# Macaron block: q and k halves exchanged by a stream shuffle, edge-only masks, and new issue orders

**Trace summary.** How to read it: one execution, slowest core, us unless ns; L and a number is a source line. 1 busy time by engine, 2 the same in 40 slices (tenths; PEclk the granted TensorE clock), 3 DMA queues, 4 the chain that set the end, 5 groups by cost and what they waited for, 6 DMA issues and landing times.

```text
span 870.4 us, 30085 instructions
## 1 busy us (share of the span) xinstructions
PE 778.0 (89%) x12736; PEld 662.2 (76%) x12736; DVE 511.8 (59%) x1073; ACT 543.3 (62%) x944; POOL 417.0 (48%) x746
## 2 busy tenths in 40 slices
PE   2469889999999999999999999999999999887764
PEld 1357778887888888788878888887878788776553
DVE  5264747667574848566675848485666658262312
ACT  2255577677768676776767686766767675645232
POOL 5266254565456364545654464645555544522011
PEclk9788999999999999999999999999999999999877
DMA  4000100101010101001010101000010101000000
GB/s 145 12 21 8 23 6 18 23 16 26 4 37 3 26 14 21 19 18 24 15 26 2 39 3 25 16 20 20 16 25 3 27 2 26 3 12 17 2 12 13
DMA packets 55621, 17.15 MB, mean 20 GB/s; under 512 B 37696, under 2 KB 54848, under 8 KB 55488
## 3 DMA queue, kind: packets, MB, share of 16 engines
q1 hardware_dynamic: 55488, 15.22, 7.5%
HBM read 6.82 MB, written 4.19 MB: 13 GB/s over the span
## 4 chain that ended last, share of the span: by engine, by line
PE 46%; issue 22%; POOL 20%; DVE 7%; ACT 5%; POOLq 0%; DMA 0%; DVEq 0%; SPq 0%; ACTq 0%
PE D L609 7%; PE bo L588 6%; PE D L468 6%; PE D L518 6%; PE bx L576 5%; PE D L470 4%; PE D L469 4%; POOL hT_back L346 3%; PE bx L548 2%; POOL hT_attn L346 2%; ACT L457 2%; POOL rstd_u L331 2%; POOL rstd_attn L339 2%; POOL rstd_gelu L325 2%; ACT act L457 2%
## 5 line engine op out<-in xcount | busy, mean ns | idle before, releaser
L708 DVE TENSOR_REDUCE nm<-bx 128x8 f32<-128x512 f32 (+4 forms) x160 | 146.2, 964 | 38.2 <-PE bx L548 38.2
L440 ACT ACTIVATE pT<-bx 128x1872 f32<-128x1872 f32 x64 | 111.7, 1745 | 53.0 <-PE bx L576 52.8
L666 DVE SCALAR_TENSOR_TENSOR th<-th,D 128x512 f32<-128x512 f32 x96 | 65.3, 681 | 81.8 <-ACT th L423 81.7
L588 PE MATMUL bo<-pT,vblk 128*32 128x156 f32 (+4 forms) x2048 | 100.0, 273 | 0.0
L518 PE MATMUL D<-wdown,act 128*128 128x128 f32 x768 | 94.6, 281 | 5.6 <-DVE act L673 5.6
L518 PEld LDWEIGHTS D<-wdown,act 128*128 128x128 f32 x768 | 89.8, 195 | 10.1 <-DVE act L673 5.8
L698 DVE TENSOR_TENSOR rot<-D,fconst 128x512 f32<-128x512 f32 x64 | 42.6, 684 | 91.3 <-PE D L470 91.3
L588 PE MATMUL bo<-pT,fconst 128*32 128x156 f32 (+4 forms) x2048 | 94.2, 268 | 0.0
L346 POOL TENSOR_TENSOR hT_back<-full_back,hT_back 128x512 fp32r<-128x512 f32 x32 | 40.7, 1271 | 110.6 <-ACT hT_back L418 63.2
L423 ACT ACTIVATE th<-D 128x512 f32<-128x512 f32 x96 | 56.7, 590 | 58.5 <-PE D L470 57.1
L673 DVE TENSOR_TENSOR act<-th,D 128x512 f32<-128x512 f32 x96 | 65.7, 687 | 32.3 <-PE D L470 28.8
(11 more groups left out here) (131 smaller groups left out, 1726.5 us busy)
## 6 DMA issues: line engine op xcount, KB each, us to landing
x_in<-in_x SPq DMA_DIRECT2D x16, 256.0 KB, 2.9
vblk<-vn SPq DMA_DIRECT2D x256, 16.0 KB, 1.8
out_y<-x SPq DMA_DIRECT2D x16, 256.0 KB, 2.5
bconst<-in_bconst SPq DMA_DIRECT2D x1, 552.0 KB, 4.4
w<-in_w SPq DMA_DIRECT2D x2, 256.0 KB, 5.2
wqkv<-in_wqkv SPq DMA_DIRECT2D x1, 320.0 KB, 3.4
fconst<-in_fconst SPq DMA_DIRECT2D x1, 276.0 KB, 4.4
gate_i<-in_w_gate SPq DMA_DIRECT2D x1, 192.0 KB, 2.4
```

The costliest lines, as they stand in the source:

```text
L440: sc.activation(pT[w][:, :, at:at + wide], bxv[:, :, 0:wide], ACT.Exp, scale=HD ** -0.5).then_inc(exp_done.sem, 1)
L588: mm = pe.matmul(bo[rows_of(g), half * T + b * BLK:half * T + b * BLK + n], still, pT[w][:, g, at:at + n], start=(b == 0 and half == 0), s ...
L666: ve.scalar_tensor_tensor(t, t, 1.0, bd[BANK["gate", w, c]][:], ALU.add, ALU.mult).then_inc(sg_done[w].sem, 1)
L708: ins = ve.tensor_reduce(nm[w][:, run[0]:run[-1] + 1].rearrange("p b g -> p g b"), bxv[:, :, at:at + wide * len(run)].rearrange("p g (b c) ...
```

**Old kernel.**

- median of 3 executions: 872.25 us (870.07 to 872.36)
- profiled execution: time, span: 872.26 us, 870.4 us
- TensorE matmul busy: 778.0 us (89%), 12736 instructions
- TensorE weight load busy: 662.2 us (76%)
- ScalarE busy: 543.3 us (62%)
- VectorE busy: 511.8 us (59%)
- GpSimd busy: 417.0 us (48%)
- mean granted TensorE clock: 0.966 of full speed

**Reference program.**

```python
x = x + 0.5 * ffn(layernorm(x))              # silu(x Wg^T) * (x Wu^T), then Wd; HIDDEN 384
x = x + block(layernorm(x))
x = x + 0.5 * ffn(layernorm(x))

# block: 16 heads of 8 features, causal window of 125 tokens
h = _layernorm(x, norm1_w, norm1_b)
Q, K, V = (proj(wq), proj(wk), proj(wv))
Q = Q * cos + _rotate_half(Q) * sin          # rotate_half: concatenate([-x2, x1]) of the 8 features
K = K * cos + _rotate_half(K) * sin
mask = jnp.where((diff >= 0) & (diff < WINDOW), 0.0, -jnp.inf)
scores = jnp.einsum('bhtd,bhsd->bhts', Q, K) / scale + mask[None, None]
attn_out = jnp.einsum('bhts,bhsd->bhtd', softmax(scores), V)
x = x + jnp.einsum('btd,ed->bte', attn_out, wo) * ls1
f = gelu(w1 @ layernorm(x) + b1) @ w2 + b2   # FFN_DIM 512
x = x + f * ls2
```

**Patch.** Each of q and k is projected once (the "qk" parts go from four to two and the weights from 4 x 128 to 2 x 128 columns). VectorE multiplies the projection by the cosine and copies it with the halves of each head exchanged by a stream shuffle; GpSimd multiplies the exchanged copy by the sine and then adds. Two of the four score units of each sequence, those whose blocks are all 156 columns wide (468 columns in all), get their mask only on the first and last 32 columns of each block, in a matmul of 192 columns that comes behind the scores. The order, the lags and the banks of all engines are new tables; on TensorE the highest lag goes from 4 to 5.

```diff
-MAX_COLS, MAIN_COLS = sum(MAX_WIDE), sum(MAIN_WIDE)
+
+
+EDGED_MAX, EDGED_MAIN = (False, True), (True, False)
+EDGE_STEP = BAND - BLK
+
+
+def edges(blocks):
+    return [BAND * n + EDGE_STEP * e + c for n in range(len(blocks)) for e in range(2) for c in range(BLK)]
+
+
+def mask_widths(units, wide, edged):
+    return [len(edges(u)) if e else sum(wide[b] for b in u) for u, e in zip(units, edged)]
+
+
+MASK_MAX, MASK_MAIN = mask_widths(MAX_UNITS, MAX_WIDE, EDGED_MAX), mask_widths(MAIN_UNITS, MAIN_WIDE, EDGED_MAIN)
+MAX_COLS, MAIN_COLS = sum(MASK_MAX), sum(MAIN_WIDE)
+MASK_COLS = MAX_COLS + sum(MASK_MAIN)
+
+
+HALVES_SWAPPED = [row // HD * HD + (row + HD // 2) % HD for row in range(BLK)]
 
 
 PE_ORDER = (
-    (3, "main", 0, 0), (4, "w1", 0), (4, "w1", 1), (4, "w1", 2), (4, "w1", 3), (2, "qk", 3), (1, "gate", "ffn1", 0),
-    (4, "w2"), (3, "nmT", 1), (3, "main", 0, 1), (1, "gate", "ffn1", 1), (1, "up", "ffn1", 0), (1, "gate", "ffn1", 2),
-    (3, "main", 1, 0), (3, "pv", 0), (3, "main", 1, 1), (1, "up", "ffn1", 1), (1, "up", "ffn1", 2), (4, "lnT", "ffn2"),
-    (2, "max", 0, 0), (1, "down", "ffn1"), (4, "gate", "ffn2", 0), (4, "gate", "ffn2", 1), (4, "up", "ffn2", 0),
-    (3, "pv", 1), (2, "v"), (2, "max", 0, 1), (4, "gate", "ffn2", 2), (3, "wo"), (1, "lnT", "attn"), (2, "max", 1, 0),
-    (4, "up", "ffn2", 1), (4, "up", "ffn2", 2), (1, "qk", 0), (0, "lnT", "ffn1"), (4, "down", "ffn2"), (2, "max", 1, 1),
-    (2, "nmT", 0), (3, "lnT", "gelu"), (1, "qk", 1), (1, "qk", 2),
+    (3, "max", 1, 0), (4, "pv", 1), (1, "gate", "ffn1", 0), (1, "gate", "ffn1", 1), (3, "nmT", 0), (3, "max", 1, 1),
+    (5, "lnT", "ffn2"), (2, "qk", 0), (4, "wo"), (3, "main", 0, 0), (1, "up", "ffn1", 0), (1, "gate", "ffn1", 2),
+    (5, "gate", "ffn2", 0), (3, "main", 0, 1), (5, "up", "ffn2", 0), (1, "up", "ffn1", 1), (3, "nmT", 1),
+    (1, "up", "ffn1", 2), (5, "gate", "ffn2", 1), (3, "main", 1, 0), (5, "up", "ffn2", 1), (2, "qk", 1),
+    (5, "gate", "ffn2", 2), (1, "down", "ffn1"), (5, "up", "ffn2", 2), (2, "v"), (4, "lnT", "gelu"), (2, "max", 0, 0),
+    (3, "pv", 0), (2, "max", 0, 1), (5, "down", "ffn2"), (4, "w1", 0), (4, "w1", 1), (4, "w1", 2), (4, "w1", 3),
+    (1, "lnT", "attn"), (3, "main", 1, 1), (4, "w2"), (0, "lnT", "ffn1"),
 )
...
-        wqk2 = two("wqk", [P, 4 * D], F32R)
+        wqk2 = two("wqk", [P, 2 * D], F32R)
...
                 elif name == "add":
-                    pool.wait_ge(rot_done.sem, rot_done.of(i, 2 * w + 2))
+                    pool.wait_ge(main_full.sem, main_full.of(i - 2))
+                    pool.wait_ge(rot_done.sem, rot_done.of(i, w + 1))
+                    turned = rot[w][:, 1].rearrange("p (s t) -> p s t", s=2)
+                    pool.tensor_tensor(turned, turned, sinT.unsqueeze(1).to_broadcast([P, 2, T]), ALU.mult).then_inc(sine_done.sem, 1)
+                    pool.wait_ge(sine_done.sem, sine_done.of(i, w + 1))
...
+            def edge_columns(g, blocks):
+
+                rows = bxv[:, g, 0:1]
+                return bass.AP(tensor=rows.tensor, offset=rows.offset,
+                               ap=[list(rows.ap[0]), [BAND, len(blocks)], [EDGE_STEP, 2], [1, BLK]])
+
+            def mask_whole(unit, table, width):
+                at = sum(width[:unit])
+                for g in range(G):
+                    pe.matmul(bxv[:, g, 0:width[unit]], spread[rows_of(g)], table[rows_of(g), at:at + width[unit]], start=True,
+                              stop=False, skip_group_check=True)
+
+            def mask_edges(unit, table, width, blocks):
+                at = sum(width[:unit])
+                for g in range(G):
+                    mm = pe.matmul(edge_columns(g, blocks), spread[rows_of(g)], table[rows_of(g), at:at + width[unit]],
+                                   start=False, stop=True, skip_group_check=True)
+                return mm
+
             def rows_of(g):
...
-                    wide = sum(MAX_WIDE[b] for b in blocks)
-                    for g in range(G):
-                        pe.matmul(bxv[:, g, 0:wide], spread[rows_of(g)], mask_max[rows_of(g), at:at + wide], start=True, stop=False,
-                                  skip_group_check=True)
+                    if not EDGED_MAX[c]:
+                        mask_whole(c, mask_max, MASK_MAX)
                     for b in blocks:
                         to, first = MAX_AT[b] - at, w * T + MAX_FROM[b]
                         for g in range(G):
                             mm = pe.matmul(bxv[:, g, to:to + MAX_WIDE[b]], qblk[w][rows_of(g), b].rearrange("p j t -> p (j t)"),
-                                           kT[par][rows_of(g), first:first + MAX_WIDE[b]], start=False, stop=True,
-                                           skip_group_check=True)
+                                           kT[par][rows_of(g), first:first + MAX_WIDE[b]],
+                                           start=(EDGED_MAX[c] and b == blocks[0]), stop=True, skip_group_check=True)
+                    if EDGED_MAX[c]:
+                        mm = mask_edges(c, mask_max, MASK_MAX, blocks)
                     mm.then_inc(max_full.sem, 1)
...
-                    wide = sum(MAIN_WIDE[b] for b in blocks)
-                    for g in range(G):
-                        pe.matmul(bxv[:, g, 0:wide], spread[rows_of(g)], mask_main[rows_of(g), at:at + wide], start=True, stop=False,
-                                  skip_group_check=True)
+                    if not EDGED_MAIN[c]:
+                        mask_whole(c, mask_main, MASK_MAIN)
                     for b in blocks:
                         to, n = MAIN_AT[b] - at, MAIN_WIDE[b]
                         for g in range(G):
                             pe.matmul(bxv[:, g, to:to + n], pick[rows_of(g)], nmT[w][rows_of(g), b * BLK:b * BLK + n],
-                                      start=False, stop=False, skip_group_check=True)
+                                      start=(EDGED_MAIN[c] and b == blocks[0]), stop=False, skip_group_check=True)
                     for b in blocks:
                         to, n = MAIN_AT[b] - at, MAIN_WIDE[b]
                         for g in range(G):
                             mm = pe.matmul(bxv[:, g, to:to + n], kblk[w][rows_of(g), b].rearrange("p j t -> p (j t)"),
                                            qT[par][rows_of(g), w * T + b * BLK:w * T + b * BLK + n], start=False, stop=True,
                                            skip_group_check=True)
+                    if EDGED_MAIN[c]:
+                        mm = mask_edges(c, mask_main, MASK_MAIN, blocks)
                     mm.then_inc(main_full.sem, 1)
...
                 elif name == "rot":
-                    ve.wait_ge(r_done.sem, r_done.of(i - 1, w // 2 + 1))
+                    ve.wait_ge(r_done.sem, r_done.of(i - 1, w + 1))
                     ve.wait_ge(qk_full.sem, qk_full.of(i, w + 1))
-                    ve.tensor_tensor(rot[w // 2][:, w % 2].rearrange("p (s t) -> p s t", s=2),
+                    ve.tensor_tensor(rot[w][:, 0].rearrange("p (s t) -> p s t", s=2),
                                      bd[BANK["qk", w]][:].rearrange("p (s t) -> p s t", s=2),
-                                     (cosT, sinT)[w % 2].unsqueeze(1).to_broadcast([P, 2, T]), ALU.mult).then_inc(rot_done.sem, 1)
+                                     cosT.unsqueeze(1).to_broadcast([P, 2, T]), ALU.mult)
+                    ve.stream_shuffle(rot[w][:, 1], bd[BANK["qk", w]][:], HALVES_SWAPPED).then_inc(rot_done.sem, 1)
...
-    arrays["wqkv"] = np.concatenate([wq, wq[:, turned], wk, wk[:, turned], wv[:, by_place]], 1)
+    arrays["wqkv"] = np.concatenate([wq, wk, wv[:, by_place]], 1)
```

More of the change, by code:

```diff
@@ L54 @@
+PE_ORDER = (
+    (3, "max", 1, 0), (4, "pv", 1), (1, "gate", "ffn1", 0), (1, "gate", "ffn1", 1), (3, "nmT", 0), (3, "max", 1, 1),
[5 rows of a table added]
+    (1, "lnT", "attn"), (3, "main", 1, 1), (4, "w2"), (0, "lnT", "ffn1"),
 )
 VE_ORDER = (
[6 rows of a table removed]
[3 rows of a table added]
+    (2, "rot", 1), (5, "sg", "ffn2", 2), (1, "res", "ffn1"), (1, "stat", "attn"), (5, "mul", "ffn2", 2),
+    (0, "stat", "ffn1"), (2, "mx", 0, 0), (5, "res", "ffn2"), (2, "mx", 0, 1), (3, "norm", 0), (4, "x2"),
 )
 SC_ORDER = (
-    (3, "nmx", 1), (3, "exp", 0, 1), (1, "tanh", "ffn1", 1), (2, "blkq", 0), (3, "exp", 1, 0), (1, "tanh", "ffn1", 2),
@@ L65 @@
[L65 to L68, removed]
+    (4, "gelu", 3), (0, "lnx", "ffn1"), (3, "exp", 1, 1), (0, "lnh", "ffn1"), (1, "lnh", "attn"), (4, "lnx", "ffn2"),
@@ L69 @@
+    (0, "tanh", "ffn1", 0), (0, "tanh", "ffn1", 1), (2, "nmx", 0), (2, "blkk", 1), (4, "lnh", "ffn2"), (2, "exp", 0, 0),
+    (0, "tanh", "ffn1", 2), (4, "tanh", "ffn2", 0), (2, "exp", 0, 1), (2, "nmx", 1), (4, "tanh", "ffn2", 1),
+    (3, "lnx", "gelu"), (2, "exp", 1, 0), (4, "tanh", "ffn2", 2), (1, "blkq", 0), (1, "blkq", 1), (1, "blkk", 0), (1, "vx"),
+    (3, "lnh", "gelu"), (0, "lnx", "attn"), (3, "gelu", 0), (3, "gelu", 1), (3, "gelu", 2),
 )
 POOL_ORDER = (
```

(34 more changed lines are left out.)

**Effect.** The kernel now needs 4.0% less time.

The changed kernel takes 836.4 us (median; 835.8 to 837.3) against 871.2 us for the kernel before: a ratio of 0.960, 95% interval 0.958 to 0.963.

What follows compares the result with a forecast made beforehand. TensorE was taken to bound the steady state, busy 188.66 of 192.8 us; 872 us less 30 us of TensorE work plus 6 us lost at the ends gave 848 us, range 836 to 863.

Steps and rivals of the forecast that it cites:

- 30 us less TensorE work: TensorE, all 16 pairs: projections and masks together save 1.9 us per pair, 30 us in all.
- work taken off TensorE shortens the pair nearly one for one: Steady state: a 48.2 us pair has only about 1.0 us of TensorE idle, so removed TensorE work shortens it almost fully.
- The waits in the new orders: Slower case: TensorE waits 2 us or more per pair for late rotations or reductions; 886 us, chance of slower 0.09.
- leaving the idle time as it is: Steady state: TensorE's idle time, about 1.0 us per pair, was assumed unchanged.
- The pair before: Steady state of the kernel before: one pair was taken to last 48.2 us, from four pairs in 192.8 us.
- The projection term: TensorE: two projections of three matmuls fewer per pair, at 0.23 us each, save 1.4 us per pair.
- The mask term: TensorE score units: masks of 192 instead of 468 columns save 0.12 us in each of four units, 0.5 us per pair.
- The engines that took the work over: VectorE keeps four passes per pair, the shuffle costing 0.68 us; GpSimd gets 2.6 us more per pair; both have room.
- The ends: Filling and draining: the last FFN one step later on TensorE costs 6 us; 12 us in the slower case.

**Why the prediction held, and which of its steps did not.**

The prediction was 848 us in a range of 836 to 863 us, from 30 us less TensorE work and 6 us lost at the ends (filling and draining of the pipeline of pairs); the kernel went from 871.2 to 836.4 us, at the very edge of the range. TensorE's work does set the changed kernel's time, but one condition of it and two terms of the sum were wrong, and the time lies inside the range in part because two errors had opposite signs.

**Main cause.** The two projections taken off TensorE shorten the steady step (the time from one pair of sequences to the next) nearly one for one, but only together with the new orders. With whole masks the steady step was 48.05 us with old orders and both projections, 47.82 us with the shuffle alone, 48.03 us with the new orders alone and 46.72 us with both; the times were 870.7, 868.0, 868.5 and 839.9 us. So of the gain of 31 us neither part brings more than 3 us by itself; 16 x 1.33 = 21 us of it are shorter steps and the rest lies at the ends. In the new orders TensorE's work sets the step: 1.31 us returns of the 6 x 0.23 = 1.4 us removed, and taking 2 us of latency out of GpSimd's LayerNorm chain left the step at 46.5 us. The edge-only masks add 0.24 us per step, which makes 46.48 us and 836.4 us.

**The step of the reasoning that failed: "work taken off TensorE shortens the pair nearly one for one", read from TensorE's busy 188.66 of 192.8 us.** That held in the new orders only. In the old orders something beside TensorE's work holds the step at 47.6 to 47.8 us when 1.4 us of that work is gone; it could not be seen before, as the projections filled TensorE's waits on it. With the shuffle alone, TensorE stands 0.8 us per step ahead of the main unit (scores for the exponentials) that opens a step, waiting for VectorE's reduction of the last maximum unit (scores for the row maximum) to free the one bank that all score units share:

```profile
447.03 2.11 DVE L752 TENSOR_REDUCE nm<-bx 128x12 f32<-128x1872 f32 x1
449.06 0.68 DVE L741 TENSOR_TENSOR rot<-D,fconst 128x512 f32<-128x512 f32 x1
```

The reduction ends at 449.14 and the main unit starts at 449.20. In the kernel before it ended at 449.76 and the main unit started at 449.81, with no wait in the profile, because two projections ended there at the same moment. All seven kernels with the old orders show the same 13.9 us from the second maximum unit to the next step's main unit: maximum unit (1.1 us), VectorE from its reduction through residual and statistics to the act products without a pause (6.2 us), the down product (2.8 us), the last maximum unit (1.1 us), its reduction (2.1 us), less than a microsecond between them. Moving a projection within this stretch, into the 0.8 us wait, removed 0.7 us of waits and left the step at 47.77 us. With both projections kept and as many matmuls (1.4 us per step) left out of the first FFN instead, 0.5 us returned. The shuffle's 0.24 us all came from the place behind the w1 products; the projection that stood ahead of the opening main unit returned nothing. Not settled is whether this stretch by itself holds the old step: a reciprocal 1.2 us shorter ahead of it left the step at 47.82 us, and none of its own links was shortened.

**The waits in the new orders.** The prediction feared 2 us or more per pair of waits for late rotations and reductions. TensorE waits 1.1 us per step there (2.9 us for a GELU and 1.5 us for reductions in four steps), against 0.9 us in the kernel before, so leaving the idle time as it is was right. The pair before took 48.05 us, not 48.2: the window of 192.8 us was slightly longer than four steps.

**The projection term** (1.4 us per pair) was sized right: 1.31 us in the new orders.

**The mask term** (0.5 us per pair) was twice too large: with the masks written whole again the step was 46.72 instead of 46.48 us and the time 839.9 instead of 836.4 us. The prediction took 468 to 192 columns in proportion, a saving of 0.12 us in each of the four units of 468 columns. The two main units save very nearly that, and the two maximum units save nothing (1.10 and 1.28 us with whole masks, 1.09 and 1.28 with edge masks). A main unit first in the kernel before and then in the changed one:

```profile
464.49 0.38 PE L566 MATMUL bx<-bconst 32*128 32x468 bf16 x4
...
464.90 1.01 PE L576 MATMUL bx<-qT,kblk 32*128 32x156 f32 x24
465.84 0.50 PE L588 MATMUL bo<-pT,vblk 128*32 128x156 f32 x8
```

```profile
445.07 0.38 PE L610 MATMUL bx<-nmT,bconst 32*128 32x156 bf16 x12
445.29 1.01 PE L615 MATMUL bx<-qT,kblk 32*128 32x156 f32 x24
446.13 0.25 PE L532 MATMUL bx<-bconst 32*128 32x192 bf16 x4
446.31 0.50 PE L490 MATMUL D<-hT_back,wup 128*128 128x512 f32 x1
```

1.35 us became 1.24 us; over six steps of the changed kernel with the masks whole and as edges the means are 1.35 and 1.23 us. From the first score matmul to the next part it is 0.94 us without the edge mask and 1.02 us with it, so the edge mask costs 0.08 us against 0.21 us for the whole one. In a maximum unit the same distance goes from 0.89 us (446.61 to 447.50 in the kernel before) to 1.09 us (411.73 to 412.82 in the changed one): there the edge mask costs 0.20 us and eats up the saving. Why the two kinds of unit differ is not known.

**The engines that took the work over** behaved as forecast. The shuffle takes 0.73 us against 0.68 us assumed, and GpSimd's busy time grew from 417.0 to 458.5 us, 2.6 us per pair. The Trainium skill, "VectorE: DVE Perf Modes", section "The perf-mode tier table (the rule you actually need)", says that the stream shuffle runs only in the slowest mode, about 2400 ns for 2048 elements, the same tier as a product of two float32 tensors; the trace agrees as to the tier (731 ns against 691 ns for 512 elements).

**The ends** went the other way. The prediction gave back 6 us for one more step of lag on TensorE. Sixteen pairs at 1.57 us (48.05 less 46.48) make 25.1 us, and the spans differ by 34.9 us, so the ends gained 9.8 us. The first result (the first w2 product of the attention block's MLP) does come 22.5 us later (142.7 instead of 120.3 us), as deeper lags suggest, but the last three steps take 106.4 instead of 145.5 us. In the old orders they stay at 48 to 50 us each while TensorE has less and less to do (busy for 40 and 36 us in the last two), with a granted clock of 0.93 and 0.79 of full speed in the last two; in the changed kernel they shrink to 42, 36 and 28 us, with 1.00 and 0.94 in the last two. A granted clock of 1.00 is the 2.4 GHz level throughout, and lower means mix in the 1.2 GHz level; both kernels show it in stretches in which TensorE was busy for less of the time. That each end is worth this is measured, but not which dependence holds the old last steps at 48 us, nor how much of them is the lower clock. The new orders with both projections kept gained 2 us in all (868.5 us), since their shorter last steps (112 us) were paid by a first result at 146 us and a stretch 3 us longer from the last w2 product to the end; so the gain at the ends, too, needs the shuffle and the orders together.

The two errors, a gain 5 us too large in the steady state and about 16 us too small at the ends, have opposite signs: together they put the time 11 of the 12 us below the forecast (the rest is the start from 872 instead of 871.2 us). That it is still inside the range is luck in part: had the steady state returned all of the 30 us, the kernel would have taken about 831 us, outside the range.

**What to carry to other kernels.**

When every engine walks a fixed order, a bottleneck engine at 98% busy does not tell what a saving is worth: look at what stands directly ahead of the places where it needs a shared buffer, and see whether the work you remove is what fills that wait. Removed work may pay only if the order is made anew around the gap, as here, and a new order only once there is less work to fit: test both alone before crediting either. And follow the last steps of a pipeline: if they keep the steady length while the bottleneck is partly idle, suspect a latency path of about that length.

**What the hardware showed that was not expected.**

- Four bf16 mask matmuls of 192 columns, one per row group, put behind the scores added 0.08 us in a main unit (1.02 against 0.94 us from the first score matmul to the next part) and 0.20 us in a maximum unit (1.09 against 0.89 us), with score matmuls of the same shape and number. Four of 468 columns ahead of the scores cost 0.21 us in both.
- The second matmul of a 512-column projection starts 0.33 us after the first when row-tiled matmuls stood ahead of it (446.31 to 446.64 in the changed kernel), and 0.23 us after it behind another projection (447.12 to 447.35). The Trainium skill, "TensorEngine Tiling (Array Packing)", section "Key Properties", says that changing the tiling mode drains TensorE. Most of the 0.10 us can't be put down to that: behind transposes, which use the full array as the projection does, the distance is 0.31 us in the kernel before.

```profile
447.72 0.64 PE L504 MATMUL D<-ident,xn 128*128 128x128 f32 x4
448.11 0.48 PE L468 MATMUL D<-hT_attn,wqk 128*128 128x512 f32 x1
448.42 0.39 PE L469 MATMUL D<-hT_attn,wqk 128*128 128x512 f32 x1
```

- Cutting 2 us of GpSimd latency from the LayerNorm chain moved the first result by 4.7 to 8.1 us in three kernels and the steady step by at most 0.02 us: while the pipeline filled, this link counted two to four times.
